# A routed transformer layer on one core: four program blocks become one, and the range flag is formed earlier

## The chip, the cores and the metric

One core of a Trainium2 chip runs the whole program. The metric is the time of one execution in microseconds (us), and the median over several runs is compared. The core has five instruction streams that run side by side and meet only at semaphores: TensorE (PE, matrix products), VectorE (DVE), ScalarE (ACT), GpSimd (POOL) and SyncE (SP, which here issues most transfers). A transfer (DMA) is issued by one of these streams and then runs by itself; it raises a semaphore when it has landed.

## The reference

The input is 16 sequences of 256 rows of 128 numbers, 4096 rows in all. Per row and layer:

```python
xn = layernorm(x) * gamma + beta
q, k, v = heads(xn @ Wq), heads(xn @ Wk), heads(xn @ Wv)      # 8 heads of 64
alpha = sigmoid(heads(xn @ Wa + ba));  k = k / max(norm(k), 1e-12)
S_t = alpha_t[..., None] * S_{t-1} + k_t[..., None] * v_t[..., None, :]   # scan over 256 steps
o_t = einsum('bhji,bhj->bhi', S_t, q_t)
x = layernorm(x + (o @ Wo + x))
...
w, idx = top-2 of softmax(x @ Wr.T) over 8 experts, w normalised to sum 1
out = sum over the 2 chosen experts of w * (silu(x @ W1[e]) * (x @ W3[e])) @ W2[e]
x = layernorm(x + out)
```

## The kernel before

The program has four parts, each written as one `nc.Block()`. A block holds one section per engine, and it ends with an all-engine barrier: each engine drains its own pipeline, reports, and goes on only when all have reported.

**Attention (block 1, lines 461 to 1178).** A loop over the 16 sequences computes the scan in closed form with a cumulative decay, and every engine's order is written out by hand. Routing is spread over it in five groups of row tiles (8, 8, 8, 4 and 4 tiles of 128 rows): DVE finds the two experts of each row (`join_rows` to `row_slots_i`), PE ranks the rows of each expert (`rank_rows`), ACT writes the normalised rows (`write_x1`, line 426), and POOL scatters each row tile twice into `expert_rows` in DRAM with indirect transfers (`send_rows`, line 451; semaphore `s_sent`). After the last sequence the routing of the last group stands alone: PE adds up the tally (line 441), DVE forms the first free place of each expert, `pad_i` (375), and the table of expert and row for each of the 40 tiles (383 to 409, semaphore `m_table`), and SP writes eight empty tiles behind the experts' rows (`send_empty`, 458 and 459, `s_pads`).

**The flag.** The closed form only holds while the decay stays in range. DVE keeps the decay's extremes of every sequence in `rng_sb` (line 1030). At the end of block 1, behind the table, it squares them, compares them and takes the minimum (1171, 1173, 1175); PE sums over the partitions (741); DVE writes `flag_i` (1178, semaphore `s_flag`).

**General path (block 2, ends at line 1181).** Each engine waits for `s_flag`, loads `flag_i` and branches (`out_of_range`, line 1208). If the flag says out of range, the whole attention and routing is computed again step by step; with these inputs the branch skips it.

**Experts (block 3, ends at line 1356).** 40 tiles of 256 rows. SP loads a tile's weights (`wt`, line 1418, 1 MB) and its rows (`xt`, line 1413). It issues the first two weight loads at once and holds the rows until `s_sent` and `s_pads` say that all rows lie in DRAM. PE transposes the rows (1447), ACT and DVE split them (1501, 1529), PE multiplies (1454 to 1456 and 1473), DVE scales by the routing weight, and POOL scatters each tile's result with two indirect transfers into `made_rows` (1580). At its end POOL waits until all 80 of these have landed (`t_made`).

**Last stage (block 4, ends at line 1589).** SP loads eight blocks of `made_rows` (1610), two loads each; POOL adds the two (1622); DVE adds the residual and takes statistics (1651, 1655 and the helper at 226 to 233); ACT normalises (1631, 1643); SP writes out (1614).

Of the kernel before, what the change touches and what calls it, by code (L numbers as in the profile page):

```python
# [29 lines left out]
DECAY_LIMIT = 40.0  # L30
# [12 lines left out]
def build(nc, x, wq, wk, wv, wa, ba_t, wo, gamma, beta, wr_t, w1, w2, w3, out):  # L43
# [40 lines left out]
    with ExitStack() as ctx:  # L84
# [376 lines left out]
        with nc.Block() as block, ExitStack() as c1:  # L461
# [100 lines left out]
            def _(pe):  # L562
# [175 lines left out]
                rank_rows(pe, NG - 1, pR)  # L738
                add_up_tally(pe, pSS[:, 0, :], 0)
                pe.wait_ge(s_fl, 3)  # L740
                nc.tensor.matmul(pO[0][0:1, 0:1], flag_f[:, 0:1], ones_col[:], start=True, stop=True).then_inc(s_flag_sum, 1)
# [238 lines left out]
            def _(dve):  # L980
# [95 lines left out]

                def row_stats(b):
                    dve.wait_ge(y_done, b + 1)
                    for n in range(TPB):
                        row_statistics(dve, TPB * b + n)  # L1080

                def step(i, p):
# [29 lines left out]
                    done_at(i, 1, None, second_top, dve)  # L1112
                    done_at(i, None, 0, row_logits, dve)
# [3 lines left out]
                    if more:  # L1117
# [47 lines left out]
                row_slots(dve, last, pR)  # L1165
                row_slots_f(dve, last)
# [3 lines left out]
                dve.wait_ge(rng_done, B)  # L1170
                nc.vector.tensor_tensor(rng_sb[:], rng_sb[:], rng_sb[:], ALU.mult).then_inc(s_fl, 1)
                dve.wait_ge(s_fl, 1)
                nc.vector.tensor_scalar(rng_sb[:], rng_sb[:], DECAY_LIMIT ** 2, None, ALU.is_lt).then_inc(s_fl, 1)
                dve.wait_ge(s_fl, 2)
                nc.vector.tensor_reduce(flag_f[:, 0:1], rng_sb[:].rearrange("p b g e -> p (b g e)"), AXIS.X,
                                        ALU.min).then_inc(s_fl, 1)
                dve.wait_ge(s_flag_sum, 1)
                nc.vector.tensor_copy(flag_i[0:1, :], pO[0][0:1, 0:1]).then_inc(s_flag, 1)


        with nc.Block() as block, ExitStack() as c3:
# [47 lines left out]
            def _(sp):  # L1229
                with out_of_range(sp):  # L1230
                    send_empty(sp, 1)
                    sp.wait_ge(s_pads, 16 * E * 2)

            @block.tensor
            def _(pe):
                with out_of_range(pe):
# [34 lines left out]
                    add_up_tally(pe, pn[:, 0:E], 1)  # L1271

# [83 lines left out]
        with nc.Block() as block, ExitStack() as c5:  # L1356
# [232 lines left out]
        with nc.Block() as block, ExitStack() as c6:  # L1589
# [16 lines left out]
            def _(sp):  # L1606
                made_v = made_d[0:TOPK * NT, :].rearrange("(k n p) d -> p k n d", p=P, k=TOPK)
# [87 lines left out]
```

## Time and profile before

| what | value |
|---|---|
| median of 3 runs | 608.31 us (607.51 to 609.6) |
| profiled execution, its own time | 609.49 us |
| its span, first to last instruction | 607.4 us |
| PE / PEld / DVE / ACT / POOL busy | 486.5 / 430.4 / 371.8 / 258.4 / 216.2 us |
| mean granted clock of TensorE | 0.909 |

The span is a little shorter than the execution's own time, since what lies before the first and after the last instruction is in the time alone. PEld is the loading of weights into TensorE, which overlaps PE. Waiting for a semaphore, branching and issuing a transfer are not counted as busy, so an engine that stands at a barrier shows as idle. A `q` behind an engine's name (SPq, POOLq) marks events of that engine's instruction queue.

### The profile page before, as it was taken

Reading aid. Unit: us, or ns where it says so; the run is one execution under the profiler, and the core shown is the slowest. Engines: PE = TensorE matmul, PEld = TensorE weight load, DVE = VectorE, ACT = ScalarE, POOL = GpSimd, SP = SyncE. Lnnn points to the kernel's source line nnn. Section 1 sums busy time; section 2 is a strip of 40 time slices with the busy share of each in tenths; the row PEclk is TensorE's granted clock in tenths of the full one; section 3 lists DMA queues with packets and bytes.
Section 4 is the critical chain, followed back from the end, with each engine's and each line's share of the span. In section 5 each row is a group of like instructions: output and inputs, shape, how many; then the busy total and the mean of one; then the engine's idle time right before and its main releaser. Section 6 shows DMA issues by size and latency. Waiting matters only on the chain. (4 is left out here: it accounts for less than half of the span.)

```text
span 607.4 us, 12126 instructions
## 1 busy us (share of the span) xinstructions
PE 486.5 (80%) x3968; PEld 430.4 (71%) x3969; DVE 371.8 (61%) x947; ACT 258.4 (43%) x585; POOL 216.2 (36%) x242
## 2 busy tenths in 40 slices
PE   1568999999999999999971029999999999998000
PEld 0558777787778888887751029999999999998000
DVE  5554676777777787787748106555554655555085
ACT  3354555555566656657521013333333233332037
POOL 5427980000003700173747102344442444333160
PEclk9977899999999999999985559999999999999655
DMA  9901660000000100010112285788887788882293
GB/s 285 364 2 75 238 231 13 2 2 1 1 2 15 51 10 2 7 50 20 41 37 90 52 302 164 268 277 271 266 263 248 268 264 264 269 275 77 64 256 104
DMA packets 49770, 83.33 MB, mean 137 GB/s; under 512 B 5392, under 2 KB 34576, under 8 KB 44592
## 3 DMA queue, kind: packets, MB, share of 16 engines
q1 hardware_dynamic: 43152, 69.99, 35.2%
q0 software_dynamic: 4656, 9.75, 4.6%
q10 hardware_dynamic: 1904, 2.89, 1.4%
q8 instruction: 28, 0.46, 0.3%
q14 instruction: 30, 0.25, 0.1%
HBM read 61.29 MB, written 21.31 MB: 136 GB/s over the span
## 5 line engine op out<-in xcount | busy, mean ns | idle before, releaser
L451 POOL DMA_INDIRECT expert_rows<-y_sb,slot_i x64 | 69.8, 1091 | 178.1 <-ACT y_sb L426 159.6
L1580 POOL DMA_INDIRECT made_rows<-yt,to_i x80 | 77.3, 966 | 149.2 <-DVE yt L1554 134.0
L1536 DVE TENSOR_TENSOR hT<-pU,sg 128x512 f32<-128x512 f32 x80 | 55.2, 691 | 73.0 <-PE pU L1456 69.5
L1506 ACT ACTIVATE sg<-pG 128x512 f32<-128x512 f32 x80 | 47.9, 598 | 121.9 <-PE pG L1456 91.3
L1473 PE MATMUL pD<-w_sb,hT 128*128 x640 | 78.2, 275 | 2.9 <-DVE hT L1536 2.9
L1473 PEld LDWEIGHTS pD<-w_sb,hT 128*128 128x128 f32 x640 | 74.6, 192 | 3.3 <-issue 3.3
L1066 DVE TENSOR_TENSOR am<-pAT,causal 128x768 f32<-128x768 f32 x64 | 60.7, 949 | 19.5 <-PE pAT L647 19.4
L667 PE MATMUL pO<-am,vs 128*64 128x256 f32 (+1 forms) x512 | 56.4, 342 | 2.3 <-DVE am L1066 2.3
L1454 PE MATMUL pG<-x_hi,wt 128*128 128x256 f32 x160 | 48.8, 305 | 0.0
L646 PE MATMUL pAT<-qd,kd 64*128 64x256 f32 x256 | 45.7, 431 | 2.9 <-DVE am L1066 1.8
L1456 PE MATMUL pU<-x_hi,wt 128*128 128x256 f32 x160 | 45.5, 285 | 0.0
L1454 PE MATMUL pU<-x_hi,wt 128*128 128x256 f32 x160 | 45.5, 285 | 0.0
L1455 PE MATMUL pU<-x_lo,wt 128*128 128x256 f32 x160 | 45.5, 284 | 0.0
L1455 PE MATMUL pG<-x_lo,wt 128*128 128x256 f32 x160 | 45.4, 284 | 0.0
L1456 PE MATMUL pG<-x_hi,wt 128*128 128x256 f32 x160 | 45.4, 284 | 0.0
L667 PEld LDWEIGHTS pO<-am,vs 128*64 128x64 f32 x512 | 31.3, 137 | 19.6 <-DVE am L1066 2.5
L820 ACT COPY ob<-pO 128x256 f32<-128x256 f32 x64 | 23.8, 371 | 35.1 <-PE pO L667 35.1
L1023 DVE TENSOR_TENSOR_SCAN lsum<-keep,sp 128x1024 f32<-128x1024 f32 x16 | 36.6, 2289 | 0.0
L1501 ACT CAST x_hi<-pX 128x256 fp32r<-128x256 f32 x40 | 14.9, 372 | 48.3 <-PE pX L1447 48.3
L1447 PE MATMUL pX<-ident,xt 128*128 128x128 f32 x80 | 15.8, 280 | 24.5 <-DMA xt<-expert_rows 23.5
L677 PE MATMUL pO<-wo_sb,ob 128*128 128x136 f32 x256 | 34.3, 289 | 0.5 <-ACT ob L820 0.5
L790 ACT ACTIVATE k<-pA 128x1024 f32<-128x1024 f32 x16 | 16.4, 1023 | 42.3 <-PE pA L221 42.3
(234 smaller groups left out, 1215.9 us busy)
## 6 DMA issues: line engine op xcount, KB each, us to landing
wt<-expert_parts SPq DMA_DIRECT2D x40, 1024.0 KB
xt<-expert_rows SPq DMA_DIRECT2D x40, 133.0 KB
expert_parts<-high SPq DMA_DIRECT2D x16, 256.0 KB, 2.6
expert_parts<-w_lo SPq DMA_DIRECT2D x16, 256.0 KB, 2.4
made<-made_rows SPq DMA_DIRECT2D x16, 256.0 KB, 5.3
x_sb<-in_L_attn_x SPq DMA_DIRECT2D x4, 512.0 KB, 8.2
w_lo<-in_L_ffn_W ACTq DMA_DIRECT2D x1, 2048.0 KB, 14.5
w_lo<-in_L_ffn_W SPq DMA_DIRECT2D x1, 2048.0 KB, 12.4
```

The lines of the kernel that those rows point to most:

```text
L451: nc.gpsimd.indirect_dma_start(out=rows_d[:, :], out_offset=bass.IndirectOffsetOnAxis(ap=slot_i[:, k, t:t + 1], axis=0), in_=y_sb[:, t, LO ...
L646: nc.tensor.matmul(pAT[:, e, 0:T], kd[r, p, g, 0:P], qd[r, p, g, :], start=True, stop=True)
L667: mm = nc.tensor.matmul(pO[g % 2][DH * e:DH * e + DH, n * P:T], vs[:, p, n, h * DH:(h + 1) * DH], am[:, 2 * (g % 2) + e, n * T:n * P + T], ...
L1023: nc.vector.tensor_tensor_scan(lsum[:].rearrange(flat), keep[:].rearrange(flat), sp[:].rearrange(flat), 0.0, ALU.mult, ALU.add).then_inc(l ...
L1066: nc.vector.tensor_tensor(am[:, 2 * (g % 2):2 * (g % 2) + 2, :], pAT[:, :, 0:3 * P], causal[:].unsqueeze(1).to_broadcast([P, HG, 3 * P]), ...
L1454: nc.tensor.matmul(out[:, c, :], wt[:, r, k, f], xh, start=True, stop=False)
L1455: nc.tensor.matmul(out[:, c, :], wt[:, r, k, f], xl, start=False, stop=False)
L1456: mm = nc.tensor.matmul(out[:, c, :], wt[:, r, k + 1, f], xh, start=False, stop=True)
L1473: mm = nc.tensor.matmul(pD[r % 2][:, n * D:(n + 1) * D], hT[:, r % 2, c, n * P:(n + 1) * P], w2_sb[:, bass.ds(e, 1), c, :].rearrange("p a ...
L1506: nc.scalar.activation(sg[:, a], pG[a][:], ACT.Silu).then_inc(t_silu, 1)
L1536: nc.vector.tensor_tensor(hT[:, r % 2, 2 * a:2 * a + 2, :], pU[a][:], sg[:, a], ALU.mult).then_inc(t_hid, 1)
L1580: nc.gpsimd.indirect_dma_start(out=made_d[:, :], out_offset=bass.IndirectOffsetOnAxis(ap=to_i[:, r, n:n + 1], axis=0), in_=yt[:, r, n, :], ...
```

## The change

The four blocks become one, so the three barriers between the parts go; the one at the end of the program stays. What the barriers had ordered is now ordered by semaphores: the last stage's SP section waits for all of `t_made` itself, and inside the general path's branch SP and PE wait for that path's own last steps. The flag's three DVE instructions move from behind the table into the last sequence (function `flag`), the sum on PE moves ahead of the tally's sum, and the copy into `flag_i` moves to the place behind the last group's `row_slots`.

```diff
-        with nc.Block() as block, ExitStack() as c1:
+        block = ctx.enter_context(nc.Block())
+
+        with ExitStack() as c1:
...
                 rank_rows(pe, NG - 1, pR)
+                nc.tensor.matmul(pO[0][0:1, 0:1], flag_f[:, 0:1], ones_col[:], start=True, stop=True).then_inc(s_flag_sum, 1)
                 add_up_tally(pe, pSS[:, 0, :], 0)
-                pe.wait_ge(s_fl, 3)
-                nc.tensor.matmul(pO[0][0:1, 0:1], flag_f[:, 0:1], ones_col[:], start=True, stop=True).then_inc(s_flag_sum, 1)
...
+                def flag():
+
+                    dve.wait_ge(rng_done, B)
+                    nc.vector.tensor_tensor(rng_sb[:], rng_sb[:], rng_sb[:], ALU.mult).then_inc(s_fl, 1)
+                    dve.wait_ge(s_fl, 1)
+                    nc.vector.tensor_scalar(rng_sb[:], rng_sb[:], DECAY_LIMIT ** 2, None, ALU.is_lt).then_inc(s_fl, 1)
+                    dve.wait_ge(s_fl, 2)
+                    nc.vector.tensor_reduce(flag_f[:, 0:1], rng_sb[:].rearrange("p b g e -> p (b g e)"), AXIS.X,
+                                            ALU.min).then_inc(s_fl, 1)
...
                     done_at(i, 1, None, second_top, dve)
+                    if not more:
+                        flag()
                     done_at(i, None, 0, row_logits, dve)
...
                 row_slots(dve, last, pR)
+                dve.wait_ge(s_flag_sum, 1)
+                nc.vector.tensor_copy(flag_i[0:1, :], pO[0][0:1, 0:1]).then_inc(s_flag, 1)
                 row_slots_f(dve, last)
                 row_slots_i(dve, last)
                 empty_and_table(dve, pSS[:, 0, :], 0)
...
-        with nc.Block() as block, ExitStack() as c3:
+        with ExitStack() as c3:
...
                     sp.wait_ge(s_pads, 16 * E * 2)
+                    sp.wait_ge(s_sent, 16 * TOPK * NTILES * 2)
+                    sp.wait_ge(m_table, TABLE * 2)
...
                     add_up_tally(pe, pn[:, 0:E], 1)
+                    pe.wait_ge(m_table, TABLE * 2)
...
-        with nc.Block() as block, ExitStack() as c5:
+        with ExitStack() as c5:
...
-        with nc.Block() as block, ExitStack() as c6:
+        with ExitStack() as c6:
...
             def _(sp):
+                for r in range(4):
+                    sp.wait_ge(t_made[r], 32 * (NSLOT // 4))
                 made_v = made_d[0:TOPK * NT, :].rearrange("(k n p) d -> p k n d", p=P, k=TOPK)
```

The order of instructions shows three places. On SP, behind the last of the eight empty tiles, before (rows read: line, instruction, tiles, and what it waits for):

```order
L459 DMA expert_rows<-empty 128x2x133
L461 UNCONDITIONAL_BRANCH
L1228 UNCONDITIONAL_BRANCH [waits barrier_Pool_Activation_PE_DVE_SP_release]
L1208 TENSOR_LOAD flag_i [waits flag_ready]
L1208 COMPARE_AND_BRANCH
```

The same place now:

```order
L459 DMA expert_rows<-empty 128x2x133
L1234 UNCONDITIONAL_BRANCH
L1214 TENSOR_LOAD flag_i [waits flag_ready]
L1214 COMPARE_AND_BRANCH
L458 TENSOR_LOAD pad_i [waits m_pad]
```

The wait for the barrier's release is gone; the load of the flag stands directly behind the last empty tile. The barrier between the general path and the experts is gone in the same way.

On SP, from the last weight load of the experts to the first load of the last stage, before:

```order
L1416 TENSOR_LOAD expert_i
L1416 ISA x2
L1418 ISA [waits t_up]
L1418 DMA wt<-expert_parts 128x2048
L1356 UNCONDITIONAL_BRANCH
L1605 UNCONDITIONAL_BRANCH [waits barrier_Pool_Activation_PE_DVE_SP_release]
L1610 DMA made<-made_rows 128x4x128 x16
```

And now:

```order
L1425 TENSOR_LOAD expert_i
L1425 ISA x2
L1427 ISA [waits t_up]
L1427 DMA wt<-expert_parts 128x2048
L1614 UNCONDITIONAL_BRANCH
L1621 DMA made<-made_rows 128x4x128 [waits t_made2,t_made3,t_made1,t_made0]
L1621 DMA made<-made_rows 128x4x128 x15
```

The first load now waits for the scatters' own semaphores in place of the barrier.

On DVE, in the last sequence behind its last `mask` (line 1066 before, 1067 now), before:

```order
L356 TENSOR_TENSOR slot_e<-chosen,pO 128x2x32 [waits m_ranks]
L1066 TENSOR_TENSOR am<-pAT,causal 128x768 [waits av_done,at_ready]
L361 TENSOR_TENSOR tally<-tally,upto 128x8
L363 TENSOR_REDUCE slot_f<-slot_e 128x2x4 [waits m_route]
L345 TENSOR_SCALAR part<-gap 128x4 [waits m_gap]
```

And now:

```order
L356 TENSOR_TENSOR slot_e<-chosen,pO 128x2x32 [waits m_ranks]
L1067 TENSOR_TENSOR am<-pAT,causal 128x768 [waits av_done,at_ready]
L1081 TENSOR_TENSOR rng_sb<-rng_sb 128x128 [waits rng_done]
L1083 TENSOR_SCALAR rng_sb<-rng_sb 128x128 [waits flag_steps]
L1085 TENSOR_REDUCE flag_f<-rng_sb 128x1 [waits flag_steps]
L361 TENSOR_TENSOR tally<-tally,upto 128x8
```

The flag's three instructions stand ahead of the fourth group's tally and slots; before, they stood behind the table.

## Rows read from the trace of the kernel before

**Rows 1.** Stretches: length, busy time (count) per engine, granted clock, DMA, GB/s.

```profile
337.00:345.60 8.60, 0.00 (x0) 0.00 (x0) 0.00 (x0) 0.00 (x0) 0.96 (x1) 0.50 0.22 42
...
359.50:364.00 4.50, 3.46 (x15) 3.12 (x16) 0.85 (x2) 2.45 (x4) 0.00 (x0) 0.50 1.02 397
364.00:400.00 36.00, 36.00 (x310) 36.00 (x310) 20.36 (x57) 11.75 (x23) 11.85 (x13) 1.00 0.68 230
```

**Rows 2.** Timeline around 337 to 360: start, duration, engine, line, idle before.

```profile
337.00 0.96 POOL L451 DMA_INDIRECT expert_rows<-y_sb,slot_i  x1 [0.30 <-issue]
337.06 0.37 SPq L459 DMA_DIRECT2D expert_rows<-empty  x1
351.44 1.53 SPq L1418 DMA_DIRECT2D wt<-expert_parts  x2
353.79 2.68 SPq L1413 DMA_DIRECT2D xt<-expert_rows  x3
...
359.53 0.66 PE L1447 MATMUL pX<-ident,xt 128*128 128x128 f32 x2 [23.51 <-DMA xt<-expert_rows]
```

**Rows 3.** Waits of SP's queue, 300 to 365: total us, times, longest.

```profile
SPq L461 <- PEq L461: 8.1, 1, 8.1
```

**Rows 4.** Line 461, the first barrier: duration in ns, start.

```profile
L461 POOLq DRAIN  x1: 14739/14739/14739, 330.7 to 330.7; - x1
```

**Rows 5.** Line 1181, the second barrier.

```profile
L1181 DVEq DRAIN  x1: 65/65/65, 350.3 to 350.3; - x1
L1181 SPq EVENT_SEMAPHORE  x1: 17/17/17, 350.5 to 350.5; - x1
```

**Rows 6.** Line 1208, the load of the flag and the branch.

```profile
L1208 SPq TENSOR_LOAD <-flag_i x1: 278/278/278, 345.7 to 345.7; - x1
...
L1208 SPq COMPARE_BRANCH  x1: 58/58/58, 346.0 to 346.0; - x1
...
L1208 PEldq COMPARE_BRANCH  x1: 3348/3348/3348, 346.3 to 346.3; - x1
```

**Rows 7.** Line 1356, the end of the experts and the third barrier.

```profile
L1356 POOLq COMPARE_BRANCH  x1: 41/41/41, 565.8 to 565.8; - x1
L1356 POOLq DRAIN  x1: 6595/6595/6595, 566.0 to 566.0; - x1
```

**Rows 8.** Timeline, end of the experts and start of the last stage.

```profile
563.49 0.97 POOL L1580 DMA_INDIRECT made_rows<-yt,to_i  x1 [0.30 <-issue]
572.84 12.09 SPq L1610 DMA_DIRECT2D made<-made_rows  x16
...
576.75 1.25 POOL L1622 TENSOR_TENSOR made<-made 128x512 f32<-128x512 f32 x1 [12.29 <-DMA made<-made_rows]
...
582.61 1.23 DVE L230 TENSOR_SCALAR fmean<-fmean 128x4 f32<-128x4 f32 x1
```

**Rows 9.** DMA issues of 337.05 to 337.2: last number is us to landing.

```profile
expert_rows<-empty SPq DMA_DIRECT2D x1, 133.0 KB, 5.5
expert_rows<-y_sb,slot_i POOLq DMA_INDIRECT x1, 5.8
```

**Rows 10.** Line 459, all eight empty tiles: us to landing.

```profile
DMA to landing us min/median/max: 2.9/4.2/5.5
```

**Rows 11.** Timeline, last sequence and the flag.

```profile
313.65 0.16 DVE L369 TENSOR_SCALAR slot_i<-slot_f 128x8 int32<-128x8 f32 x1
...
314.73 1.65 ACT L426 ACTIVATE y_sb<-y_sb,shift,rs 128x128 f32<-128x128 f32 x4
...
318.92 0.44 DVE L1074 SCALAR_TENSOR_TENSOR y_sb<-x_sb,pO 128x272 f32<-128x272 f32 x1 [5.11 <-PE pO L677]
...
334.81 0.29 DVE L1171 TENSOR_TENSOR rng_sb<-rng_sb 128x128 f32<-128x128 f32 x1
...
336.05 0.15 DVE L1178 CAST flag_i<-pO 1x1 int32<-1x1 f32 x1 [0.28 <-PE pO L741]
```

**Rows 12.** Line 1580, the experts' scatters: min/median/max ns, first and last start.

```profile
L1580 POOL DMA_INDIRECT made_rows<-yt,to_i x80: 962/966/980, 370.5 to 563.5; - x80
```

More of the change, by code:

```diff
@@ L1168, in _ @@
                 empty_and_table(dve, pSS[:, 0, :], 0)
[L1170 to L1178, printed above, removed]
-        with nc.Block() as block, ExitStack() as c3:
+        with ExitStack() as c3:
             def sb3(name, shape):
```

## The prediction

> **What bounds the kernel now.** I read the table by stage first. In the experts' stage TensorE is busy without a pause at a granted clock of 1.00 (2.4 GHz), and nothing in the change touches what it does there [rows 1]. The change must therefore show in the two seams around that stage, so I read the timeline there, then the waits of SP, then each barrier's line.
>
> At the first seam the last work of the attention part is POOL's scatter, which ends at 337.96, and SP's last empty tile, issued by 337.43. SP issues the next thing, the first expert weights, at 351.44, the first rows at 353.79, and TensorE's first transpose starts at 359.53 after 23.5 us without work [rows 2]. In the stretch from 337 to 345.6 no other engine computes at all [rows 1]. SP stands at the first barrier for 8.1 us [rows 3]. The wait is put down to TensorE's queue, but the drain that ends last is POOL's: it is queued from 330.7 and lasts 14.74 us, to 345.4, which is 7.5 us past the end of POOL's last instruction [rows 4]. Then SP loads the flag and branches in 0.4 us [rows 6], and waits again at the second barrier, where DVE's drain comes only at 350.3 and SP is let go at 350.5 [rows 5].
>
> At the second seam POOL's last scatter ends at 564.46 and POOL passes its wait for all 80 landings at 565.8. Its drain then lasts 6.6 us, to 572.6, with nothing of its own left to do [rows 7]. Only then, at 572.84, does SP issue the first load of the last stage; POOL's first add starts at 576.75 [rows 8]. From there to the end of the span is 30.6 us, a chain of loads, adds, statistics and stores that the change leaves alone.
>
> **The change, part by part.** *First seam, weights.* Without the barriers SP goes from its last empty tile (337.43) to the flag's load and branch, 0.4 us with some 0.1 ahead [rows 6], and then needs the 0.9 us that lie between its release at 350.5 and the weights' issue at 351.44 [rows 2, 5]. That puts the first weights at 338.8, 12.6 us earlier. It needs the table, which is complete at about 334.8, where the flag's old instructions begin [rows 11].
>
> *First seam, rows.* The rows still wait for all scatters and empty tiles. The last scatter, issued at 337.00, lands 5.8 us later, at 342.8; the last empty tile, issued at 337.06, lands 5.5 later, at 342.6 [rows 2, 9]. From the wait to the issue SP needs about 0.8 (353.79 less the end of the weights' issue at 352.97) [rows 2]. That puts the first rows at 343.6, 10.2 us earlier. The new wait is thus the scatters' landing, about 2.5 us on SP, with the row loads queued behind it and TensorE waiting for those.
>
> *When TensorE starts.* Before, the first transpose came 5.7 us after its rows were issued and 8.1 after the first weights [rows 2]. The rows queue behind 2 MB of weights there; now the weights have a lead of 4.8 us instead of 2.35. If the rows still take 5.7, TensorE starts at 349.3. If they land as fast as an undisturbed empty tile of the same 133 KB, 2.9 [rows 10], it would be 346.5; then the weights would bind, at 338.8 + 8.1 = 346.9. So 346.9 to 349.3, a gain of 12.6 to 10.2. A lead that is twice as long lets most of the weights pass, so I take 347.5, a gain of 12.0.
>
> One thing is taken off. The weights now start to move near 341, while the last scatters are landing, and the trace shows no case of that. Beside the empty tiles a scatter takes 5.8 us to land [rows 9]. Nothing excludes a delay of 0, and I bound it above by 2.8 us, the difference between a load of 133 KB behind the weights (5.7) and the fastest empty tile of that size (2.9). The scatters' data are few by then, so I take 0.6. **First seam: 11.4 us** (7.4 to 12.6).
>
> The Trainium skill, page "DMA: Bandwidth & Descriptors", section "Issuing engines are not separate DMA queues", says that transfers from SP, ACT and POOL run on the same 16 engines and interleave. By that rule the early weights do slow the scatters, and the sum would lie nearer its lower end; the 5.8 us agree with it in kind.
>
> *Second seam.* SP now waits for the landings directly, which POOL's row puts at 565.8, and issues about 0.1 later, where it issued at 572.84: 6.9 us. The first load then lands as late after its issue as before (576.75 less 572.84 is 3.9), so the first add falls at 569.8, if POOL can work then. That is the unknown: the drain shows POOL's queue closed until 572.6 [rows 7], and no row shows a POOL add soon after a scatter. If whatever the drain waited for also blocks an add, the add starts at 572.6 and the gain is 4.1. A scatter follows a scatter after 0.30 us [rows 8], so the drain itself is the likelier owner of the 6.6 us. **Second seam: 6.9 us** (4.1 to 6.9).
>
> *The flag.* Before, DVE's three instructions, TensorE's sum and the copy lasted from 334.81 to 336.20 [rows 11], under POOL's drain, so their removal there gives nothing by itself. In the last sequence the three cost about 1.0 us ahead of `slot_i`, which moves from 313.8 to 314.8. POOL needs it together with ACT's rows, which end at 316.38, and DVE then idles 5.1 us until 318.92 [rows 11]. Cover is 2.5 us, cost 0; without the cover it would be 1.0. The copy into `flag_i` (0.15) now stands ahead of the last tally, and TensorE's tally sum, `pad_i`, the empty tiles and the table queue behind it. It shifts the empty tiles by up to 0.2, and their landing from 342.6 to 342.8, level with the scatters: cost 0, at most 0.2. The waits added inside the general path are skipped with it.
>
> *Clock.* TensorE begins the experts at 0.50 (1.2 GHz) after its idle time and has 1.00 from 364 on [rows 1]. It was at 0.50 in the idle stretch from 337 too, so I expect the same slow start, moved forward.
>
> Sum: 11.4 + 6.9 = 18.3 us. The profiled span goes from 607.4 to 589.1 and its own time from 609.49 to 591.2. That execution is 1.2 above the median of the runs, and 608.31 less 18.3 gives **590.0 us**.
>
> **Rivals.** *POOL stays closed after its scatters:* gain 11.4 + 4.1 = 15.5, 592.8 us. For it speaks that the drain lasts 6 us and more at both seams and that all landings were in at the second [rows 4, 7]; against it, that scatters follow each other freely.
>
> *The rows are late:* scatters delayed by the full 2.8 us and rows at 5.7 give 7.4 at the first seam, 14.3 in all, 594.0 us.
>
> *SP stalls at a branch.* TensorE's skip over the general path takes 3.35 us, SP's 0.06 [rows 6]. If SP's longer run without a barrier pays TensorE's price once, the weights go out at 342.1 and the rows at about 344.5, TensorE starts by 350.2, and the gain is 9.3 + 6.9 = 16.2: 592.1 us. The Trainium skill, page "Runtime: NRT & Kernel Launch", section "Instruction fetch mechanics", says that a taken branch to code outside the fetched window waits for a fetch. By that rule TensorE's row is explained, and the merge, which keeps all branches, could move such a stall onto SP.
>
> *Slower:* the drains may have emptied something that POOL's scatters fill. Without the drain 144 scatters run on end, where 64 and 80 did. A tile takes 4.9 us (370.5 to 563.5, less one scatter's 1.27, for 39 tiles [rows 8, 12]), POOL's two scatters 2.5 [rows 8]. Each scatter must grow by 1.2 us before POOL binds; at 1.4 us more the 18.3 us are used up, and at 1.5 more 40 tiles lose about 25 us: 615 us. Nothing in 80 scatters in a row of 962 to 980 ns points to it [rows 12].
>
> *No change:* the seams would have to be set by landings, not by drains, to within 2 us; the two rows of landing times speak against it [rows 7, 9].
>
> **Chances.** Forecast 0.66; POOL closed 0.12; rows late 0.10; SP stall 0.06; slower 0.03; no change 0.03. About 0.3% (1.8 us) is what a measurement of this kernel can tell from no change. Faster takes the first four, 0.94. The range: the best case of both seams is 12.6 + 6.9, 588.8, and if one of the long small vector rows of the last stage (1.23 us, [rows 8]) falls away with another phase of POOL's adds, 587.6; the runs' own spread of about 1 us takes it to 586.5. At the other end lie the rivals up to 594.0, with 0.5 of spread: 594.5.
>
> **What would show it.** In the changed profile SP's first weights at about 338.8 and first rows at about 343.6, the first transpose at about 348.1, the first load of the last stage 0.1 after the last landing and POOL's first add 3.9 after it. TensorE's 200 us in between should be the same length. A first add that waits for nothing the loads explain, a scatter longer than 980 ns, or a gap on SP between flag and weights would prove me wrong.

## The result, and the profile of the changed kernel

| | before | changed |
|---|---|---|
| median of 4 runs each, us | 608.44 (607.51 to 609.60) | 591.28 (589.97 to 592.46) |
| ratio, with its 95% interval | 1 | 0.9693 (0.9658 to 0.9728) |
| profiled execution: own time / span, us | 609.49 / 607.4 | 589.97 / 588.2 |
| mean granted clock of TensorE | 0.909 | 0.925 |

The change makes the kernel faster by 17.2 us in the medians; 590.0 us had been forecast. The profiled execution of before (609.49) lies near the upper end of its runs, and that of the changed kernel is the fastest of its four. The two traces therefore differ by more than the medians, by 19.2 us of span. Two executions of the experiments were in a slower state, one of the kernel before beside e1 (2661.65 us) and the profiled one of e6 (604.73 us), and the medians and ratios below are without them.

**The first seam.** The timeline of the changed kernel from 325 to 348 us has the same columns as [rows 2]; line 1427 is what was 1418, line 1422 was 1413, and line 1456 was 1447.

```profile
335.69 0.97 POOL L451 DMA_INDIRECT expert_rows<-y_sb,slot_i  x1 [0.31 <-issue]
...
337.35 1.52 SPq L1427 DMA_DIRECT2D wt<-expert_parts  x2
...
341.70 2.66 SPq L1422 DMA_DIRECT2D xt<-expert_rows  x3
...
346.64 0.66 PE L1456 MATMUL pX<-ident,xt 128*128 128x128 f32 x2 [22.20 <-DMA xt<-expert_rows]
```

The last row scatter of POOL starts at 335.69, and everything after it is best read from there, since the attention part ahead of it took 1.3 us less in this execution. The weights go out 1.66 us after that start (before, 14.44), the first rows 6.01 us after it (16.79), and TensorE's first transpose comes 10.95 us after it (22.53). The seam has lost 11.58 us.

What SP waits for there stands in its waits of 330 to 360 us (waiting line, what it waited for, total us, times, longest), and the landing of the last scatter in the table of transfers issued at 335.6 to 335.7 us (last number: us to landing).

```profile
SPq L1435 <- DMA expert_rows<-empty: 1.9, 1, 1.9
SPq L1420 <- DMA expert_rows<-y_sb,slot_i: 0.2, 1, 0.2
```

```profile
expert_rows<-empty SPq DMA_DIRECT2D x1, 133.0 KB, 5.3
expert_rows<-y_sb,slot_i POOLq DMA_INDIRECT x1, 5.3
```

The 8.1 us at the barrier [rows 3] are gone. In their place stand 2.1 us for landings, the empty tile and the scatter both at about 341. A second wait is gone too. In the kernel before, the same view as in [rows 3] has one at the second barrier:

```profile
SPq L1181 <- PEq L1181: 4.3, 1, 4.3
```

This one is not POOL's drain, which takes 0.12 us there: TensorE's branch over the general path ends at about 349.7 [rows 6] and DVE's drain comes at 350.3 [rows 5]. What holds DVE until then, no row shows.

Counted from the last scatter, the first rows go out 10.78 us earlier, and four things add up to that. The first barrier had let SP go at 345.6, 2.8 us after the last scatter had landed (342.8). The flag's load, the branch and the second barrier had taken another 4.9 us, to 350.5. From there to the rows, with the weights issued in between, it had been 3.3 us; in the changed kernel the weights are out already, and the rows follow 0.7 us behind the landing, which saves 2.6. The last 0.5 is a faster landing. So POOL's drain is only a part of the first seam. What it alone is worth there, no run shows.

**The second seam.** The timeline around the end of the experts, against [rows 8]: line 1589 was 1580, line 1621 was 1610, line 1633 was 1622.

```profile
551.30 0.97 POOL L1589 DMA_INDIRECT made_rows<-yt,to_i  x1 [0.30 <-issue]
...
553.63 12.26 SPq L1621 DMA_DIRECT2D made<-made_rows  x16
...
557.66 1.26 POOL L1633 TENSOR_TENSOR made<-made 128x512 f32<-128x512 f32 x1 [5.39 <-DMA made<-made_rows]
```

SP issues the first load 2.33 us after the start of the last scatter (before, 9.35), and POOL's first add starts 6.36 us after it (before, 13.26). The seam has lost 6.90 us. POOL adds 4.03 us after the load's issue, as it did before (3.91): nothing keeps it closed. Its drain has not vanished. It stands at the end of the one block, line 84 (duration in ns, start).

```profile
L84 POOLq DRAIN  x1: 7930/7930/7930, 570.4 to 570.4; - x1
...
L84 SPq DRAIN  x1: 7/7/7, 588.0 to 588.0; - x1
```

It runs from 570.4 to 578.3, partly under POOL's last add, while other engines still work until SP, the last of them, ends at 588.0. In [rows 7] the same drain stood on the path.

**Where the 19.2 us came from.** I use five landmarks in every trace: A, the start of the last row scatter; T, the first transpose; Z, the start of the experts' last scatter; F, the first add of the last stage; E, the end of the span. All are in us, read from the timelines.

| trace | A | A to T | T to Z | Z to F | F to E | span |
|---|---|---|---|---|---|---|
| before | 337.00 | 22.53 | 203.96 | 13.26 | 30.65 | 607.4 |
| changed | 335.69 | 10.95 | 204.66 | 6.36 | 30.54 | 588.2 |
| gain | 1.31 | 11.58 | -0.70 | 6.90 | 0.11 | 19.2 |

A to T is the first seam and Z to F the second. Together they give 18.48 us. The experts between them (T to Z) and the last stage (F to E) are the same within 0.7 us.

### The profile page after: what moved, and what is told of

Same layout as the page of the kernel before. It is cut to its first block, busy times and chain, and to the rows that moved or that the text cites. A ratio compares the mean times of both kernels' runs of the same rounds, so it can differ in the third digit from the quotient of the medians.

```text
span 588.2 us, 12095 instructions
## 1 busy us (share of the span) xinstructions
PE 484.8 (82%) x3968; PEld 429.4 (73%) x3969; DVE 369.8 (63%) x947; ACT 258.4 (44%) x585; POOL 216.3 (37%) x242
## 4 chain that ended last, share of the span: by engine, by line
PE 76%; DVE 9%; DMA 4%; issue 4%; POOL 3%; SPq 2%; ACT 2%; DVEq 0%; ACTq 0%; POOLq 0%
PE pD L1482 12%; PE pB L221 9%; PE pO L669 8%; PE pA L221 7%; PE pAT L648 7%; PE pO L679 5%; PE pU L1465 3%; PE pG L1463 3%; PE pU L1463 3%; PE pU L1464 3%; PE pG L1464 3%; PE pG L1465 3%; PE pAT L649 2%; POOL expert_rows L451 2%; PE pO L630 2%
## 5 line engine op out<-in xcount | busy, mean ns | idle before, releaser
L648 PEld LDWEIGHTS pAT<-qd,kd 64*128 64x128 f32 x256 | 19.9, 187 | 19.2 <-DVE am L1067 8.6
L679 PE MATMUL pO<-wo_sb,ob 128*128 128x136 f32 x256 | 32.4, 280 | 0.5 <-ACT ob L821 0.5
## 6 DMA issues: line engine op xcount, KB each, us to landing
w_lo<-in_L_ffn_W SPq DMA_DIRECT2D x1, 2048.0 KB, 11.1
```

The source lines that it names most:

```text
L648: nc.tensor.matmul(pAT[:, e, 0:T], kd[r, p, g, 0:P], qd[r, p, g, :], start=True, stop=True)
L679: mm = nc.tensor.matmul(pY[:, n, :], ob[:, g, n * P:(n + 1) * P], wo_sb[:, g, :], start=g == 0, stop=g == G - 1)
```

## The experiments

The theory under test: the gain is what two drains of POOL had cost, one at each seam, and the flag's move is worth nothing. (At the first seam that is too narrow, as the second barrier's 4.3 us show; no experiment takes the first two barriers apart.) The main rivals were that the early flag, or an early skip over the general path, gives part of it; that a longer run of scatters without a drain costs something; and that early weights delay the scatters or the rows. Each group below was timed beside its own runs of the kernel before. All landmarks stand in one table behind the experiments.

### The change again, and the merge without the early flag

e1 is the changed kernel as it is, for its spread. e2 merges the blocks, but leaves the flag's work behind the empty tiles and the table, where it had been. The edit of e2 against the change, cut at the dots:

```diff
-                nc.tensor.matmul(pO[0][0:1, 0:1], flag_f[:, 0:1], ones_col[:], start=True, stop=True).then_inc(s_flag_sum, 1)
                 add_up_tally(pe, pSS[:, 0, :], 0)
+                pe.wait_ge(s_fl, 3)
+                nc.tensor.matmul(pO[0][0:1, 0:1], flag_f[:, 0:1], ones_col[:], start=True, stop=True).then_inc(s_flag_sum, 1)
...
-                    if not more:
-                        flag()
...
-                dve.wait_ge(s_flag_sum, 1)
-                nc.vector.tensor_copy(flag_i[0:1, :], pO[0][0:1, 0:1]).then_inc(s_flag, 1)
...
+                dve.wait_ge(rng_done, B)
+                nc.vector.tensor_tensor(rng_sb[:], rng_sb[:], rng_sb[:], ALU.mult).then_inc(s_fl, 1)
...
+                dve.wait_ge(s_flag_sum, 1)
+                nc.vector.tensor_copy(flag_i[0:1, :], pO[0][0:1, 0:1]).then_inc(s_flag, 1)
```

> The changed kernel once more, unaltered, for its spread and as the base of the runs beside it. Its four times so far lie in two groups, near 590.0 and near 592.4. If TensorE's granted clock sets the group (the trace of 588.2 shows the experts' stage starting at 0.50 for some 8 us, before for 4.5 us, and the last project_out at full clock, before at half), the new times fall in the same two groups, the median between 590 and 592.5, and the trace, whichever group it is from, differs from the last only in how long the stretches at half clock are. Rival: the spread lies in the transfers; then first rows to first transpose, or last scatter to first add, differ by over 1 us between the two traces.

> One block as in the change, but the flag is formed behind the table as before. Theory: the early flag is worth nothing, since SP is with the empty tiles until 335.9 and the flag would be ready about 1.4 us behind the table's end at 332.2, at 333.6: same as the changed kernel within 0.5 us. Rival: engines that need the flag late pay their branch (4.2 us on TensorE) in the open: TensorE's first transpose later by 1 us or more, total 592.5 or more.

e1 had a median of 592.96 (591.69 to 593.91), ratio 0.9743 (0.9715 to 0.9772); e2 had 592.74 (590.19 to 593.85) and the same ratio. The two groups of times expected for e1 did not come back, and the sign of its rival did: from the first rows to the first transpose it is 6.60 us in e1 and 4.94 in the first trace of the same kernel. From the last scatter to the transpose the two differ by 0.44 us alone, so what makes the spread stays open. In the merged kernel the early flag is worth nothing. The trace of e2 shows why, in its timeline, then at line 1211 (the load of the flag and the branch), then in the timeline again.

```profile
333.14 0.15 DVE L1180 CAST flag_i<-pO 1x1 int32<-1x1 f32 x1 [0.28 <-PE pO L743]
```

```profile
L1211 PEldq COMPARE_BRANCH  x1: 4178/4178/4178, 333.9 to 333.9; - x1
...
L1211 SPq TENSOR_LOAD <-flag_i x1: 290/290/290, 334.5 to 334.5; - x1
```

```profile
335.97 1.52 SPq L1424 DMA_DIRECT2D wt<-expert_parts  x2
...
346.64 0.66 PE L1453 MATMUL pX<-ident,xt 128*128 128x128 f32 x2 [13.53 <-DMA xt<-expert_rows]
```

The flag is ready at 333.3, and SP reads it only at 334.5, after its last empty tile. TensorE's branch over the general path lasts 4.18 us, longer than the 3.35 of [rows 6], but ends at 338.1, 8.5 us before its rows. In the changed kernel that branch lasts 4.22 us and starts at 324.4, since the flag is copied at 323.57; both places are under other waits.

### The flag alone

e3 keeps the four blocks and moves only the flag, exactly as the change does. Its edit against the kernel before, cut:

```diff
-                add_up_tally(pe, pSS[:, 0, :], 0)
-                pe.wait_ge(s_fl, 3)
                 nc.tensor.matmul(pO[0][0:1, 0:1], flag_f[:, 0:1], ones_col[:], start=True, stop=True).then_inc(s_flag_sum, 1)
+                add_up_tally(pe, pSS[:, 0, :], 0)
...
+                    if not more:
+                        flag()
```

> The four blocks and their barriers as before; only the flag moves to its new places. Theory: no change (608.4 within 1 us), since POOL's drain ends 9 us after the flag's old place at both ends. Rival: the 1.4 us that the flag took behind the table come off.

It measured 611.0 against 610.62, a ratio of 1.0008 (0.9975 to 1.0041). A to T is 22.43 us, as before. At the first barrier the line of e3 reads as in [rows 4]:

```profile
L461 POOLq DRAIN  x1: 15941/15941/15941, 328.4 to 328.4; - x1
```

The drain ends at 344.3, 7.4 us after the end of the last scatter (335.97 plus 0.97). SP waits 4.3 us at the second barrier, as before, where DVE's drain comes at 349.1. Without the merge the flag does nothing.

### Each seam by itself

e4 is the kernel before with its experts and last stage in one block, so that only the third barrier is gone. e5 is the changed kernel with that barrier put back, so that only the first two are gone.

```diff
 e4
-        with nc.Block() as block, ExitStack() as c5:
+        block = ctx.enter_context(nc.Block())
+        with ExitStack() as c5:
...
-        with nc.Block() as block, ExitStack() as c6:
+        with ExitStack() as c6:
...
+                for r in range(4):
+                    sp.wait_ge(t_made[r], 32 * (NSLOT // 4))
```

```diff
 e5, against the change
-        block = ctx.enter_context(nc.Block())
+        blk = ExitStack()
+        block = blk.enter_context(nc.Block())
...
-        with ExitStack() as c6:
+        blk.close()
+        with nc.Block() as block, ExitStack() as c6:
...
-                for r in range(4):
-                    sp.wait_ge(t_made[r], 32 * (NSLOT // 4))
```

> The first two barriers and the flag as before; only experts and last stage share a block, and SP waits for the landings of the scatters itself. Theory: 6.9 us less, 601.5, first add 4 us after the first load. Rival: POOL's drain was covering work that the first barrier had also emptied, so with one drain less POOL's adds start later; gain 4.1 us, 604.3.

> Attention, general path and experts share a block with the flag in its new places; the third barrier stays. Theory: the two seams add up, so this loses 6.9 us against the changed kernel: 598.2, 10 to 11 us below before. Rival: the drain at the third barrier now has all 144 scatters behind it instead of 80 and takes longer than 6.6 us, total 600 or more.

The second seam alone gave 604.13 against 610.62, 6.5 us, ratio 0.9899 (0.9859 to 0.9940). The first alone gave 600.24, 10.4 us, ratio 0.9822 (0.9782 to 0.9862). The sum, 16.9 us, is the change's 17.2 to within the spread, so the two seams add. e5 takes away the first two barriers together, so it doesn't show what each of them costs. The timeline of e4 at the second seam:

```profile
569.71 0.96 POOL L1582 DMA_INDIRECT made_rows<-yt,to_i  x1 [0.30 <-issue]
...
572.03 12.29 SPq L1614 DMA_DIRECT2D made<-made_rows  x16
...
575.89 1.25 POOL L1626 TENSOR_TENSOR made<-made 128x512 f32<-128x512 f32 x1 [5.23 <-DMA made<-made_rows]
```

The median alone would not decide between the 6.9 us of the forecast and a smaller gain. Z to F, 6.18 us against 13.26, does: POOL is open. In e5 the barrier is back, and line 1599 of its trace, where the experts end, shows what it costs after 144 scatters in one block.

```profile
L1599 POOLq COMPARE_BRANCH  x1: 41/41/41, 556.7 to 556.7; - x1
L1599 POOLq DRAIN  x1: 6608/6608/6608, 556.9 to 556.9; - x1
```

It lasts 6608 ns, where it lasted 6595 after 80 [rows 7]. So its length doesn't grow with the number of scatters since the block began.

### The drain without the barrier

e6 is the changed kernel with one instruction added: POOL drains at the head of the last stage. SP and the others don't wait for it.

```diff
+                pool.drain()
```

> The changed kernel with one instruction more: POOL drains its pipeline by itself between its wait for the scatters' landings and the first add of the last stage, with no barrier. Theory: the drain after indirect transfers costs POOL about 6.6 us wherever it stands, so it lasts from 553.7 to 560.3 and the first add comes 2.6 us later, total about 593.9; the drain at the end of the program, 7.9 us in the changed kernel, then shrinks to about 1.3. Rival: the time belonged to the barrier and not to the drain: the drain takes under 1 us, total 591.3, and the last drain keeps its 7.9.

Line 1631 (the added drain), line 84 (the end of the block), and the timeline of e6:

```profile
L1631 POOLq DRAIN  x1: 6608/6608/6608, 564.0 to 564.0; - x1
```

```profile
L84 POOLq DRAIN  x1: 1398/1398/1398, 580.8 to 580.8; - x1
```

```profile
563.83 12.48 SPq L1621 DMA_DIRECT2D made<-made_rows  x16
...
570.73 6.60 POOL L1634 TENSOR_TENSOR made<-made 128x512 f32<-128x512 f32 x5 [8.26 <-issue]
572.02 1.74 DVE L1663 TENSOR_TENSOR made<-made,y_sb 128x512 f32<-128x512 f32 x1 [12.59 <-POOL made L1634]
```

The drain lasts 6.61 us with no barrier around it and all landings in, and the drain at the end shrinks from 7.93 to 1.40, which is the time that POOL's last add still runs (580.85 to 582.14): whichever drain comes first after the scatters pays, once. The first add falls at 570.73, right after it, 6.9 us after its load's issue, so Z to F is 9.24, 2.9 us longer than in the changed kernel, which is the drain less the 4 us that the load takes anyway. It is the drain that closes POOL, not the scatters.

The median was 598.72 (595.74 to 600.21), ratio 0.9803 (0.9761 to 0.9844). That is 11.9 us below the kernel before, where the changed kernel stood 16.2 to 17.8 us below it: a loss of 4.3 to 5.9 us, and only 2.6 had been expected. The trace shows 2.9 of it in Z to F and some 1.7 in F to E, which is 32.27 against 30.54: five adds now run back to back, and the first sum on DVE takes 1.74 us against 0.69 in the changed kernel. But this trace is of the longest of the six executions (604.73), so its 1.7 us are a hint only, and its long A and T to Z are not read.

### What sets the first transpose

Four kernels move the weights and the empty tiles. e7 issues the weights behind SP's waits for the landings. e8 sends the empty tiles from ACT's queue, so that SP comes to the weights sooner. e9 keeps one 1 MB transfer of weights ahead of the rows and sends the second behind the second rows. e10 is e9 with the edit of e8. e11 is the changed kernel once more, beside e9 and e10.

```diff
 e7
-                            weights_of(0, 0)
-                            weights_of(1, 1)
                             sp.wait_ge(s_sent, 16 * TOPK * NTILES)
                             sp.wait_ge(s_pads, 16 * E)
+                            weights_of(0, 0)
+                            weights_of(1, 1)
```

```diff
 e8
-                send_empty(sync, 0)
...
+                send_empty(act, 0)
```

```diff
 e9
-                            weights_of(1, 1)
...
+                        if j == 1:
+                            weights_of(1, 1)
```

> The changed kernel, but SP waits for the scatters and the empty tiles before it issues the first two weight loads, so weights and rows go out together as they did before the change. Theory (the weights' lead is worth something and their traffic delays the scatters little): the wait ends at 341.0 or slightly earlier, weights at 341.9, first transpose 8.1 later at 350.0, 3.4 us later than in the changed kernel: about 594.7. Rival (the early weights hold up the last scatters by as much as they gain): the wait ends 2 us or more earlier, at 339 or before, and the total is within 1 us of the changed kernel.

> The changed kernel, but ACT's queue issues the eight empty tiles in place of SP's, which then has nothing before the first weights but the table. Theory (SP's eight empty tiles of 1.2 us each hold the weights): weights at about 333.1, 4.2 us earlier, in place by the time the rows go out at 341.7; the rows then land in 2.4 to 2.9 us instead of 4.9: first transpose 2 us earlier, total about 2 us below the changed kernel. Rival (weights, scatters and empty tiles share the transfer engines): the scatters land up to 2.8 us later and the total is the same or up to 1 us more.

> The changed kernel, but SP issues only the first tile's weights ahead of the wait for the scatters; the second tile's follow behind the first two loads of rows. In the traces of the changed kernel the first transpose comes 10.9 to 12.3 us after the last row scatter starts: scatter's landing 4.0 to 7.0, rows' issue 0.7, rows' landing behind 2 MB of weights 4.2 to 6.6. Theory (the rows queue behind the weights): with 1 MB ahead the rows land 2 us sooner, first transpose 8.5 to 10 us after the last scatter, total 2 us below the changed kernel beside it. Rival (the second tile's weights are then late): TensorE waits for them once and the expert stage, 204 us from first transpose to last scatter, is longer by the 2 us gained.

> As the run with one weight load early, and in addition ACT's queue issues the empty tiles, so the one load goes out before the last scatter starts. With both loads that early the last scatter took 7.2 us to land and the rows 2.4. Theory: with 1 MB it takes about 5.5 and the rows 2.4, first transpose 8.6 us after the last scatter starts, total 2 to 3 us below the changed kernel. Rival: the weights still hold up the scatter's landing to 7 us, first transpose at 10 us or later, no gain over the other run.

> The changed kernel unaltered, as the base beside the two runs with later weights: first transpose 10.9 to 12.3 us after the last row scatter starts, first add 6.2 to 6.4 us after the last expert scatter starts, total 17 us below before. What varies is when the last row scatter starts, 335 to 341 us in the traces so far, which lies ahead of everything that the change touches.

e7 measured 593.26 (588.61 to 596.88), ratio 0.9735 (0.9691 to 0.9779). Its timeline:

```profile
341.52 1.51 SPq L1427 DMA_DIRECT2D wt<-expert_parts  x2
343.78 2.65 SPq L1422 DMA_DIRECT2D xt<-expert_rows  x3
...
350.84 0.66 PE L1456 MATMUL pX<-ident,xt 128*128 128x128 f32 x2 [25.03 <-DMA xt<-expert_rows]
```

A to T is 14.39, 3.4 us more than in the changed kernel, though the rows go out 7.33 after A, only 1.3 later; they then take 7.06 to the transpose, against 4.94, having only 2.3 us of lead to the weights. The median rises by only 0.3 over e1, within the spread: what early weights are worth is shown in the trace, not in the time. The total is the rival's, but not its reason: the last scatter lands at 340.65, where the rival wanted 339 or before.

e8 measured 592.27 (587.80 to 594.33), ratio 0.9727 (0.9686 to 0.9768), the same as e1. Its timeline, the landings of its last empty tile and its last scatter, and SP's wait for them:

```profile
335.05 1.58 SPq L1427 DMA_DIRECT2D wt<-expert_parts  x2
336.85 0.97 POOL L451 DMA_INDIRECT expert_rows<-y_sb,slot_i  x1 [0.30 <-issue]
...
345.43 2.70 SPq L1422 DMA_DIRECT2D xt<-expert_rows  x3
...
347.82 0.66 PE L1456 MATMUL pX<-ident,xt 128*128 128x128 f32 x2 [21.60 <-DMA xt<-expert_rows]
```

```profile
expert_rows<-empty ACTq DMA_DIRECT2D x1, 133.0 KB, 8.8
```

```profile
expert_rows<-y_sb,slot_i POOLq DMA_INDIRECT x1, 7.2
```

```profile
SPq L1435 <- DMA expert_rows<-empty: 8.0, 1, 8.0
```

The weights are out 1.8 us ahead of the last scatter, and the rows need only 2.39 us to the transpose. But the last empty tile, issued at 335.9, lands after 8.8 us, at 344.7, and the last scatter after 7.2, at 344.1. SP's wait ends with the empty tile, the rows go out 8.58 after A, and A to T stays at 10.97. What the rows win, these landings give back, as the rival had it.

e9 measured 588.97 (585.55 to 589.64), ratio 0.9672 (0.9629 to 0.9714), where e11 measured 591.35 (589.40 to 592.88), 0.9719 (0.9678 to 0.9761), in the same set. Its timeline:

```profile
339.79 0.38 SPq L1427 DMA_DIRECT2D wt<-expert_parts  x1
343.67 1.53 SPq L1422 DMA_DIRECT2D xt<-expert_rows  x2
...
346.19 0.66 PE L1457 MATMUL pX<-ident,xt 128*128 128x128 f32 x2 [19.32 <-DMA xt<-expert_rows]
```

Behind 1 MB of weights instead of 2 the rows take 2.52 us to the transpose, A to T falls to 8.05, and nothing behind it grows (T to Z is 204.16). The version is 2.4 us below e11 in the medians; four of its six times lie below e11's fastest, while the intervals of the two ratios overlap. Against the kernel before it gains 20.2 us, and I would keep it. e10 measured 590.25 (587.90 to 592.66), ratio 0.9698 (0.9653 to 0.9742): its last scatter (7.0 us) and its last empty tile (8.3) both land at about 344.8, and A to T is 10.15. That is the rival's case again: empty tiles on ACT's queue add nothing here either.

**The landmarks of all the traces**, in us, with the landing of the last row scatter and the time from the first rows' issue to the first transpose:

| trace | A | landing | rows to T | A to T | T to Z | Z to F | F to E |
|---|---|---|---|---|---|---|---|
| before | 337.00 | 5.8 | 5.74 | 22.53 | 203.96 | 13.26 | 30.65 |
| changed | 335.69 | 5.3 | 4.94 | 10.95 | 204.66 | 6.36 | 30.54 |
| e1 | 338.28 | 4.0 | 6.60 | 11.39 | 204.40 | 6.20 | 29.63 |
| e2 | 335.37 | 4.3 | 6.26 | 11.27 | 204.08 | 6.24 | 31.44 |
| e3 | 335.97 | 5.6 | 5.81 | 22.43 | 206.50 | 13.34 | 30.86 |
| e4 | 340.32 | 6.8 | 5.92 | 23.64 | 205.75 | 6.18 | 30.61 |
| e5 | 338.26 | 7.0 | 4.52 | 12.27 | 203.85 | 13.17 | 30.95 |
| e6 | 341.41 | 6.9 | 4.16 | 11.82 | 208.26 | 9.24 | 32.27 |
| e7 | 336.45 | 4.2 | 7.06 | 14.39 | 204.44 | 6.32 | 30.40 |
| e8 | 336.85 | 7.2 | 2.39 | 10.97 | 204.27 | 6.36 | 30.45 |
| e9 | 338.14 | 4.8 | 2.52 | 8.05 | 204.16 | 6.24 | 30.81 |
| e10 | 337.84 | 7.0 | 2.36 | 10.15 | 204.40 | 6.20 | 30.81 |
| e11 | 337.48 | 4.3 | 5.91 | 10.98 | 204.92 | 6.23 | 30.49 |

## Why the prediction was right, and where it missed

**The sum.** 18.3 us were forecast and the seams gave 18.48 in the trace (11.58 and 6.90, forecast 11.4 and 6.9). The time, 591.28, lies 1.3 us above the forecast. In the three sets the changed kernel stands 17.2, 16.2 and 17.8 us below the kernel before. About 1 to 2 us are thus missing from the medians, while each trace of the change has its seams. The attention part ahead of A (335.4 to 340.3 over the traces without e6) and the experts (203.9 to 206.5) vary by more than that, so I can't say where it went.

**First weights.** Forecast 1.8 us after A (338.8 less 337.00); measured 1.66. Right. No stall of SP stands there: the load of the flag and the branch at line 1214 take 0.38 us in the changed kernel.

```profile
L1214 PEldq COMPARE_BRANCH  x1: 4218/4218/4218, 324.4 to 324.4; - x1
...
L1214 SPq TENSOR_LOAD <-flag_i x1: 321/321/321, 335.9 to 335.9; - x1
L1214 SPq COMPARE_BRANCH  x1: 58/58/58, 336.3 to 336.3; - x1
```

So the rival of a stalling branch is out. By the rule of the Trainium skill, page "Runtime: NRT & Kernel Launch", section "Instruction fetch mechanics", a taken branch whose target is outside the fetched pages waits for a fetch; TensorE's 4.22 us agree with it, SP's 0.06 show that SP's branch did not pay it.

**First rows.** Forecast 6.6 us after A; measured 6.01, since the last scatter landed in 5.3 us instead of 5.8. Right in kind.

**First transpose.** Forecast 11.1 us after A, 0.6 of delay included; measured 10.95. Here two terms of mine were off and cancelled, so it is luck that their sum fits. The rows were to take 3.9 us, because a lead of 4.8 us "lets most of the weights pass". They took 4.94 in this trace, and 6.60, 6.26 and 5.91 in e1, e2 and e11: the lead of the weights doesn't carry most of them past, and in these three the rows took as long as the rival *The rows are late* had them take (5.7), or longer. From the first weights to the first transpose it is 9.29 us in the changed kernel, 9.74 in e1, 10.67 in e2, 9.33 in e11 and 9.32 in e7, with the rows 2.26 to 4.41 us behind the weights, where I had read 8.1 from [rows 2]. That is no fixed time of the 2 MB: e3 and e4, which keep the first two barriers, have 8.2 and 8.3, and e5 and e6, whose rows go out 6.4 and 6.8 us behind the weights, have 10.9 and 11.0. Why it is longer in the merged kernels stays open. That the rows wait behind the weights, e8 and e9 confirm: with a lead of 10.4 us, or with half of the weights ahead, the rows take 2.4 and 2.5 us. The other term, 0.6 us for weights that slow the last scatter, is not to be seen: it lands in 4.0 to 7.0 us with weights issued 0.6 to 1.7 us after it, and in 4.2 to 6.8 without (e7, e3, e4, the kernel before). The Trainium skill, page "DMA: Bandwidth & Descriptors", section "Issuing engines are not separate DMA queues", says that transfers of all issuing engines interleave on the same 16 engines. Rows and weights are both issued by SP, so they don't test that; the late landings of e8 and e10 (7.0 to 7.2 us, the empty tile 8.3 to 8.8) would fit it. But e5 and e6 show 7.0 and 6.9 us with the weights behind the scatter, so what sets a landing stays open.

**The second seam.** SP's load was to come 2.4 us after Z, and came 2.33 after; the add was to come 3.9 after the load, and came 4.03 after. Right, and the open question, whether POOL stays closed after its scatters, is answered by e4 and e6: an add waits for nothing, a drain costs 6.6 us. The rival POOL-closed (15.5 us) is out.

**The flag.** Costed at nothing, with three instructions ahead of `slot_i` under cover. In the changed kernel's timeline they stand there:

```profile
312.65 0.28 DVE L1081 TENSOR_TENSOR rng_sb<-rng_sb 128x128 f32<-128x128 f32 x1
...
313.23 0.29 DVE L1085 TENSOR_REDUCE flag_f<-rng_sb 128x1 f32<-128x128 f32 x1
...
314.33 0.16 DVE L369 TENSOR_SCALAR slot_i<-slot_f 128x8 int32<-128x8 f32 x1
...
316.31 0.44 DVE L1075 SCALAR_TENSOR_TENSOR y_sb<-x_sb,pO 128x272 f32<-128x272 f32 x1 [1.82 <-PE pO L679]
```

`slot_i` comes 0.68 us later (1.0 was expected), and DVE still idles 1.82 us ahead of the next residual. The 5.1 us of [rows 11] were longer because TensorE ran the output projection there at a granted clock of 0.51 and at 1.00 in this execution, as the same 24 matmuls show in the tables by stretch of before and of the changed kernel:

```profile
312.90:318.90 6.00, 5.49 (x24) 4.39 (x24) 0.81 (x7) 1.92 (x5) 1.38 (x2) 0.51 0.03 11
```

```profile
312.80:316.30 3.50, 2.98 (x24) 2.39 (x24) 1.52 (x10) 1.92 (x5) 0.00 (x0) 1.00 0.00 0
```

At the end of that projection the changed kernel is 2.6 us ahead, of which 1.3 are left at A. The change doesn't set that clock: the projection's 16 matmuls last 4.00 us in the trace of before, 2.12 in that of the changed kernel and in that of e4, whose attention part is that of before, and 2.90 and 2.96 in e7 and e8. With e3 at 1.0008 and e2 equal to e1, the cost is 0 and so is the gain.

**Clock.** I expected the same slow start of the experts. The table by stretch of the changed kernel (columns as in [rows 1]):

```profile
346.60:350.00 3.40, 2.35 (x10) 2.01 (x11) 0.85 (x2) 1.35 (x3) 0.00 (x0) 0.50 0.91 297
350.00:352.00 2.00, 2.00 (x12) 2.00 (x11) 0.36 (x1) 1.28 (x2) 0.00 (x0) 0.50 1.00 313
352.00:356.00 4.00, 4.00 (x29) 4.00 (x29) 1.49 (x3) 1.52 (x3) 0.00 (x0) 0.78 0.36 152
356.00:400.00 44.00, 44.00 (x381) 44.00 (x381) 25.45 (x73) 14.16 (x28) 17.40 (x18) 1.00 0.76 248
```

TensorE starts at 0.50 (1.2 GHz) after its idle time and has 1.00 (2.4 GHz) from 356 at the latest. The slow part was 4.5 us and is 5.4 at 0.50 and some more in the next stretch. T to Z is 0.7 us longer than before, but it ranges from 203.85 to 206.50 over the traces without e6, so whether the clock cost anything is not shown.

**Scatters without a drain.** All 80 of the changed kernel took 962 to 984 ns, as in [rows 12], and T to Z is unchanged, so the slower rival is out.

## What to carry to other kernels

Before merging blocks, look at which engine's drain ends last at each barrier and how far it reaches past the landing of the data that comes next. At the second seam that excess was nearly all that the merge gave, 6.8 of 6.9 us. At the first it was 2.8, and what had stood in a row behind the barrier (a branch, another barrier, the issue of the weights) gave most of the other 8.8. The moved flag was worth nothing. Then read the new bound where the barrier stood: behind this change the first rows waited for 2 MB of weights queued ahead of them, and halving these took 2.9 us off the seam in the traces, 2.4 off the medians, though the intervals of the two ratios overlap. Where a term is a few us, compare landmarks inside a trace rather than medians, since the stages ahead of the change moved by up to 5 us between executions.

## What the runs showed of the hardware that I had not expected

- POOL's drain after its indirect transfers lasts 6595 to 6608 ns in four traces (before, e3, e5, e6), whether 80 or 144 scatters came ahead and though all of them had landed. It doesn't wear off: in the changed kernel the drain is queued 19 us after the last scatter (551.30 to 570.4), and from the end of POOL's last add (571.7) to the end of the drain (578.3) it is again 6.6 us, but other work covers it. A further drain with no scatter since then takes 0.12 us at the second barrier of the kernel before. At the first barrier, where the scatters were still landing, the drain ended 7.4 to 8.5 us after the last scatter's end and 2.6 to 2.8 after its landing (before, e3, e4); which of the two sets its end there stays open.
- The vector engine's small steps of the last stage can take eight times as long when they start during an add of POOL. In the changed kernel's timeline the one below lasts 1.24 us, to 571.7, where POOL's pair of adds ends; the next tile's same step, with POOL done, lasts 0.16.

```profile
568.89 2.80 POOL L1633 TENSOR_TENSOR made<-made 128x512 f32<-128x512 f32 x2 [0.52 <-DMA made<-made_rows]
...
570.47 1.24 DVE L228 TENSOR_TENSOR fvar<-fst 128x4 f32<-128x4 f32 x1
...
573.95 0.16 DVE L228 TENSOR_TENSOR fvar<-fst 128x4 f32<-128x4 f32 x1
```

  The kernel before has three such steps too, one of them in [rows 8]. By the Trainium skill, page "SBUF — State Buffer", section "Terms", VectorE and GpSimd share a port pair that one of them holds for a whole instruction while the other is blocked; the step's end at the add's end agrees with that. Not every step of DVE meets it, though: a sum of 128x512 from 561.70 (0.68 us) and four statistics from 569.37 (0.87) ran beside an add of POOL at the length that they have without one.
- A taken branch over the same code costs TensorE 3.34 to 4.24 us over all the traces and SP 0.05 to 0.06.
